# Four held x row tiles per group of layer 1 in place of three, a ring of eight in the node stage, one end signal per series of fetches

### What is the reference?

```python
h = relu(layernorm(x))
deg = segment_sum(ones, src)                      # per node
dis = where(deg > 0, deg ** -0.5, 0)
w = dis[src] * edge_weight * dis[dst];  w = where(src == dst, 0, w)
x = x + segment_sum(w[:, None] * h[dst], src) + (dis * dis)[:, None] * h      # layer 1
h = relu(layernorm(x))
filt = silu(edge_attr_50 @ We1 + be1) @ We2 + be2
agg = segment_sum(h[src] * filt, dst)
x = x + h + silu(agg @ Wn1 + bn1) @ Wn2 + bn2                                 # layer 2
```

### Which lines change?

X_AT names four tiles of each group in place of three, so 152 raw x tiles are held in place of 114, and 38 fewer gathers are made from g_table (one in each group but the first and the tail). The ring of x groups in the node stage has 8 places in place of 12, and statistics run 6 groups ahead in place of 7. A batch of fetches after the coefficients has 8 tiles in place of 6; the first 50 are as before; so 30 are left for after the last coefficients in place of 10. Of each series of fetches only the last one raises the signal that GpSimd waits for. The splitting of the bias b2e into bf16 terms moves from GpSimd at the end of the node stage to VectorE at the end of layer 1. In layer 1 the row numbers of group 0 are picked per unit of five tiles, and the zeroing stores of m_table are issued after both spreads of a group.

```diff
@@ -31,7 +31,7 @@
 K = 10
 NG = T // K
 PAIRS = K // 2
-RING = 12
+RING = 8
 OUT_RING = 4
 SUMS_RING = 8
 BATCH = 4
@@ -39,12 +39,12 @@
 PACE = 1
 UNIT = 5
 UNITS = K // UNIT
-AHEAD = 7
-X_AT = (4, 8, 9)
-X_RUNS = ((4, 0, 1), (8, 1, 2))
+AHEAD = 6
+X_AT = (3, 4, 8, 9)
+X_RUNS = ((3, 0, 2), (8, 2, 2))
 XT = len(X_AT)
 X_TILES = (NG - 1) * XT
-X_EARLY, X_LATE, X_BATCH = 46, 4, 6
+X_EARLY, X_LATE, X_BATCH = 46, 4, 8
 DEEP = 16
 ZW = 132
 EPS = 1e-5
@@ -232,15 +232,16 @@
             def pool_program(self, pool):
 
                 pool_steps.eng = pool
-                at = X_EARLY + X_LATE
+                at, batches = X_EARLY + X_LATE, 2
                 for g in range(0, NG, BATCH):
                     many, b = min(BATCH, NG - g), g % RING
-                    pool.wait_ge(x_rows_asked, min(at, X_TILES))
+                    pool.wait_ge(x_rows_asked, batches)
                     self.coefficients(nc.gpsimd, pool_steps, g, b, b // BATCH, many, K, P, "both" if g else "shift")
                     if g + BATCH < NG:
-                        fetch_x_rows(pool, at, X_BATCH)
+                        batches += fetch_x_rows(pool, at, X_BATCH)
                         at += X_BATCH
-                self.coefficients(nc.gpsimd, pool_steps, NG, NG % RING, RING // BATCH - 1, 1, 1, TAIL)
+                slot = (NG % RING // BATCH + 1) % (RING // BATCH)
+                self.coefficients(nc.gpsimd, pool_steps, NG, NG % RING, slot, 1, 1, TAIL)
                 fetch_x_rows(pool, at, X_TILES)
 
         def node_group_ahead(g, i, b, m):
@@ -264,11 +265,14 @@
 
         def fetch_x_rows(pool, at, many):
 
-            for which in range(at, min(at + many, X_TILES)):
+            end = min(at + many, X_TILES)
+            for which in range(at, end):
                 col = (1 + which // XT) * K + X_AT[which % XT]
+                asked = {"engine_sem": x_rows_asked} if which == end - 1 else {}
                 pool.indirect_dma_start(x_rows[:, which, :], None, x[:, :],
-                                        bass.IndirectOffsetOnAxis(dst_i[:, col:col + 1], axis=0),
-                                        engine_sem=x_rows_asked).then_inc(x_rows_in, 16)
+                                        bass.IndirectOffsetOnAxis(dst_i[:, col:col + 1], axis=0), **asked
+                                        ).then_inc(x_rows_in, 16)
+            return at < end
 
         nodes_1_stack = ctx.enter_context(ExitStack())
         nodes_1 = LayernormNodes(nodes_1_stack, "_n1", x, None, dis_all, AHEAD)
@@ -360,7 +364,7 @@
                 pool_steps.eng = pool
                 pool.wait_ge(edges_in, 16 * 6)
                 fetch_x_rows(pool, 0, X_EARLY)
-                pool.wait_ge(x_rows_asked, X_EARLY)
+                pool.wait_ge(x_rows_asked, 1)
                 nodes_1.coefficients(nc.gpsimd, pool_steps, 0, 0, 0, BATCH, K, P, "scale")
                 fetch_x_rows(pool, X_EARLY, X_LATE)
 
@@ -484,7 +488,6 @@
             gt, zt = buf("gt", [P, OUT_RING, K, D]), buf("zt", [P, OUT_RING, K, ZW])
             s_now = buf("s_now", [P, OUT_RING, K])
             xt, g_ready = nodes_1.rows, flag("g_ready")
-            rest, term = buf("rest", [3 * Q, D]), buf("term", [3 * Q, D])
             z_ready = flag("z_ready")
             fill_set = flag("fill_set2")
             block = ph.enter_context(nc.Block())
@@ -530,16 +533,6 @@
             def _(pool):
                 nodes_1.pool_program(pool)
                 pool.wait_ge(x_rows_in, 16 * X_TILES)
-                pool.wait_ge(weights_in, 16 * 8)
-                pool_steps.link(nc.gpsimd.tensor_copy(rest[:, :], b2e[:, :]))
-                for quadrant in range(3):
-                    pool_steps.link(nc.gpsimd.tensor_copy(b2e_terms[:, 0:D], rest[:, :]))
-                    for at in range(quadrant + 1, 3):
-                        later = slice(at * Q, (at + 1) * Q)
-                        pool_steps.link(nc.gpsimd.tensor_copy(term[later, :], b2e_terms[later, 0:D]))
-                        pool_steps.link(nc.gpsimd.tensor_tensor(rest[later, :], rest[later, :], term[later, :],
-                                                                ALU.subtract))
-                pool_steps.link(nc.gpsimd.tensor_copy(b2e_terms[:, D:2 * D], b2e_terms[:, 0:D]))
 
             @block.scalar
             def _(act):
@@ -578,6 +571,7 @@
                 dup, detour = buf("dup", [P, K]), buf("detour", [P, K])
                 head_p = [bank(f"head_p{k}", FIRST) for k in range(UNITS)]
                 rest_p = [bank(f"rest_p{k}", D) for k in range(UNITS)]
+                rest, term = (ph.enter_context(nc.sbuf_tensor(f"{n}_1", [3 * Q, D], F32)) for n in ("rest", "term"))
                 x_spread = buf("x_spread", [P, 2, XT * P], I32)
                 x_hot, x_main = buf("x_hot", [P, XT * P]), buf("x_main", [P, XT * P])
                 x_r, x_dis, x_dis_terms = buf("x_r", [P, NG, XT]), buf("x_dis", [P, 2, XT]), buf("x_dis_terms", [P, XT, T + 1], BF16)
@@ -653,7 +647,8 @@
                             sp.dma_start(spread[:, b, at:at + many],
                                          src_by_tile[bass.ds(g * (K * P) + at, many)].partition_broadcast(P)
                                          ).then_inc(spread_in[b], 16)
-                            if tiles == K:
+                        if tiles == K:
+                            for k in range(UNITS):
                                 sp.dma_start(rows(m_table)[:, bass.ds(g * K + k * UNIT, UNIT), :],
                                              zeros[:, 0:UNIT * D].rearrange("p (k d) -> p k d", d=D)).then_inc(cleared, 16)
 
@@ -683,8 +678,10 @@
                                 gather(g + 1, 1 - b, 0, units(size(g + 1)[0])[0], size(g + 1)[1])
                             pool.wait_ge(sums_added, g * (K * 16) + (k * UNIT * 16 + 16))
                             pool.sem_inc(added, 1)
-                            if k == 0:
-                                pool.wait_ge(rows_picked, g + 1)
+                            if isinstance(g, int) and g == 0:
+                                pool.wait_ge(rows_picked, k + 1)
+                            elif k == 0:
+                                pool.wait_ge(rows_picked, g + UNITS)
                             pool.wait_ge(sums_ready, g * UNITS + (k + UNITS + 1))
                             pool.sem_inc(waited, 1)
                             for j in unit:
@@ -733,21 +730,25 @@
                                 accum_out=dup[0:n, j:j + 1])
                         last.then_inc(compared, 1)
 
-                    def pick_rows(g, b, tiles, n):
-
-                        dve.wait_ge(compared, g * UNITS + (len(units(tiles)) + 2 * UNITS))
-                        mine, many, way = key[0:n, b, 0:tiles], dup[0:n, 0:tiles], detour[0:n, 0:tiles]
-                        steps.link(nc.vector.tensor_tensor(way, spare_rows[0:n, 0:tiles], mine, ALU.subtract))
+                    def pick_rows(g, b, js, n, to):
+
+                        dve.wait_ge(compared, to)
+                        at = slice(js[0], js[-1] + 1)
+                        mine, many, way = key[0:n, b, at], dup[0:n, at], detour[0:n, at]
+                        steps.link(nc.vector.tensor_tensor(way, spare_rows[0:n, at], mine, ALU.subtract))
                         steps.link(nc.vector.scalar_tensor_tensor(out=way, in0=many, scalar=1.0, in1=way,
                                                                   op0=ALU.is_gt, op1=ALU.mult))
                         dve.wait_ge(added, g * UNITS + (UNITS + 1))
-                        nc.vector.tensor_tensor(sums_at[0:n, b, 0:tiles], mine, way, ALU.add).then_inc(rows_picked, 1)
+                        nc.vector.tensor_tensor(sums_at[0:n, b, at], mine, way, ALU.add).then_inc(rows_picked, 1)
 
                     def edges(g, i, b, tiles, n):
                         stage_keys(g, i, b, tiles, n)
                         for k, unit in enumerate(units(tiles)):
                             compare(g, b, k, unit, n)
-                        pick_rows(g, b, tiles, n)
+                            if isinstance(g, int) and g == 0:
+                                pick_rows(g, b, unit, n, 2 * UNITS + k + 1)
+                        if not isinstance(g, int) or g > 0:
+                            pick_rows(g, b, range(tiles), n, g * UNITS + (len(units(tiles)) + 2 * UNITS))
 
                     def x_positions():
 
@@ -799,7 +800,7 @@
                                 dve.wait_ge(gathered[b][k], arrived(g, i, b, k))
                             stage_indices(g + 2, b, *size(g + 2))
                         if size(g + 1)[0]:
-                            dve.wait_ge(rows_picked, g + 1)
+                            dve.wait_ge(rows_picked, g + UNITS)
                             edges(g + 1, i + b, 1 - b, *size(g + 1))
                         if with_x(g + 2):
                             x_edges(g + 2, i + 1, b)
@@ -811,6 +812,16 @@
                     dve.wait_ge(x_rows_in, 16 * X_TILES)
```

(10 more changed lines are left out.)

### What does the profiler show before the change?

How to read it: one execution, slowest core, us unless ns; L and a number is a source line. 1 busy time by engine, 2 the same in 40 slices (tenths; PEclk the granted TensorE clock), 3 DMA queues, 4 the chain that set the end, 5 groups by cost and what they waited for, 6 DMA issues and landing times. The chain is left out here.

```text
span 3105.4 us, 38267 instructions
## 1 busy us (share of the span) xinstructions
PE 1535.2 (49%) x7069; PEld 1228.2 (40%) x7069; DVE 1781.7 (57%) x7599; ACT 986.4 (32%) x2441; POOL 2349.0 (76%) x2046
## 2 busy tenths in 40 slices
PE   5400044444445454544265565555555655556397
PEld 3200034343434343434144444444444444444396
DVE  9879666666766676666254444444445445545154
ACT  7468501010101000010144333333333333433264
POOL 9876668888888888888677777777777777777596
PEclk9855567677766767676576666666666666665699
DMA  3079845555555555554354454444544445454399
GB/s 137 20 291 413 309 71 90 98 87 98 89 99 87 98 90 95 90 93 74 76 122 95 95 99 97 97 95 97 108 102 96 102 98 110 105 103 101 72 415 396
DMA packets 262154, 396.91 MB, mean 128 GB/s; under 512 B 40425, under 2 KB 191489, under 8 KB 262017
## 3 DMA queue, kind: packets, MB, share of 16 engines
q1 hardware_dynamic: 124416, 291.52, 26.9%
q0 software_dynamic: 137600, 104.17, 26.4%
HBM read 214.32 MB, written 170.72 MB: 124 GB/s over the span
## 5 line engine op out<-in xcount | busy, mean ns | idle before, releaser
L1045 POOL DMA_INDIRECT m_table<-sums,sums_at x391 | 629.3, 1609 | 273.5 <-DMA m_table<-sums,sums_at 120.4
L691 POOL DMA_INDIRECT z_table<-sums,sums_at x391 | 623.0, 1593 | 138.6 <-issue 118.3
L864 PE MATMUL head_p<-got,same 128*128 128x128 f32 x2186 | 355.5, 338 | 292.7 <-DMA got<-g_table,gather_at 292.7
L1024 POOL DMA_INDIRECT got<-z_table,gather_at x391 | 391.3, 1001 | 122.6 <-issue 118.0
L864 PEld LDWEIGHTS head_p<-got,same 128*128 128x128 f32 x2186 | 351.5, 253 | 322.0 <-issue 271.1
L874 PE MATMUL dis_p<-dis_all,x_hot 128*128 128x391 f32 x228 | 158.0, 864 | 556.0 <-DVE x_hot L777 556.0
L1268 PE MATMUL pair_sums<-same,message 128*128 128x256 f32 x390 | 203.9, 619 | 458.7 <-DVE message L1130 458.7
L674 POOL DMA_INDIRECT got<-g_table,gather_at x277 | 287.6, 1038 | 84.5 <-issue 84.2
L874 PEld LDWEIGHTS dis_p<-dis_all,x_hot 128*128 128x128 f32 x228 | 70.0, 327 | 611.3 <-DVE x_hot L777 563.4
L1268 PEld LDWEIGHTS pair_sums<-same,message 128*128 128x128 f32 x390 | 84.6, 270 | 558.2 <-issue 513.9
L1130 DVE TENSOR_TENSOR message<-normed,filter_p 128x256 f32<-128x256 f32 x196 | 82.2, 419 | 303.9 <-PE filter_p L1252 199.6
(11 more groups left out here) (173 smaller groups left out, 3657.6 us busy)
## 6 DMA issues: line engine op xcount, KB each, us to landing
z_table<-zt SPq DMA_DIRECT2D x39, 660.0 KB, 11.2
zr<-z_table SPq DMA_DIRECT2D x39, 660.0 KB, 6.9
rows_n<-in_x SPq DMA_DIRECT2D x39, 640.0 KB, 9.7
g_table<-gt SPq DMA_DIRECT2D x39, 640.0 KB, 8.1
spread<-in_src_by_tile SPq DMA_DIRECT2D x78, 320.0 KB, 3.8
m_table<-zeros SPq DMA_DIRECT2D x78, 320.0 KB, 4.2
spread<-in_dst_by_tile SPq DMA_DIRECT2D x195, 128.0 KB, 3.2
mn<-m_table SPq DMA_DIRECT2D x39, 640.0 KB, 12.2
```

The costliest lines, as they stand in the source:

```text
L691: pool.indirect_dma_start(z_table[:, :], bass.IndirectOffsetOnAxis(sums_at[0:n, b, j:j + 1], axis=0), sums[0:n, b, j, :], None, compute_op ...
L864: last = nc.tensor.matmul(to, same[0:n, b, k, at:at + n], got[0:n, b, unit[later], :], start=(later == m), stop=(later == len(unit) - 1))
L1024: pool.indirect_dma_start(got[0:n, b, j, :], None, z_table[:, :], bass.IndirectOffsetOnAxis(gather_at[0:n, b, j:j + 1], axis=0)).then_inc( ...
L1045: pool.indirect_dma_start(m_table[:, :], bass.IndirectOffsetOnAxis(sums_at[0:n, b, j:j + 1], axis=0), sums[0:n, b, j, :], None, compute_op ...
```

### How long did it take before?

| | |
|---|---|
| median of 3 runs | 3078.97 us (3077.84 to 3080.35) |
| the profiled execution's own time | 3107.15 us |
| its span | 3105.4 us |
| busy: POOL (GpSimd) / DVE (VectorE) / PE (TensorE) / ACT (ScalarE) | 76% / 57% / 49% / 32% |
| L691 z_table<-sums (scatter-add of layer 1) | x391, 1593 ns each |
| L674 got<-g_table (gather of layer 1) | x277, 1038 ns each |
| L269 x_rows<-in_x (fetch of raw x) | x114, 1780 ns each |
| L874 dis_p<-dis_all (lookup of dis, matmul) | x228, 864 ns each |
| rows_n<-in_x (load of a group of x), issue to landing | x39, 640 KB, 9.7 us |
| z_table<-zt (store of a group), issue to landing | x39, 660 KB, 11.2 us |

### Faster or slower?

The edit saved 1.2% of the run time.

The kernel took 3046.22 us (median of four runs, 3043.53 to 3050.67) against 3079.66 us for the kernel before (four runs, 3077.84 to 3094.42): a ratio of 0.9882, with a 95% interval of 0.985 to 0.9915, or 33 us less. The profiled execution took 3047.04 us, its span is 3045.3 us.

A forecast was written before the change was run, and what follows sets the result against it. The prediction took GpSimd to bound layer 1's edge loop and full DMA engines the node stage. It summed 3079 - 51 + 31 + 1 = 3060 us, range 3042 to 3082.

The forecast's parts named there:

- Layer 1 gains 1.35 us per group, 51 us in all: Layer 1 edge loop: one gather fewer per group takes 1.35 us off GpSimd, over 38 groups, minus 51 us.
- The ring of eight costs about 9 us: Node stage: four groups fewer loaded beforehand cost 6 us; statistics rows asked for later cost a few us.
- way to the other side: Node stage: load, statistics and combine cycle at 7.2 us per group, adding some 65 us, 3115 us; slower given 0.16.
- Eighteen more fetches inside the stage: Node stage: 18 more row fetches are about 3 us of transfer, bringing GpSimd level with the DMA engines.
- Twenty more fetches behind the last coefficients: Node stage end: 30 fetches in place of 10, 1.3 us apart, cost 26 us, of which about 19 show.
- GpSimd's bias steps: Node stage end: these 4 us, now moved to VectorE, were held to lie under the last stores.
- The end signal brings nothing: Fetch series: sharing one signal gives nothing, as the gap is 0.3 us with or without a signal each.
- The start of layer 1 costs 1 us: Layer 1 start: a lookup and wider compares more, minus an earlier spread, change it by 1 us.
- Layer 2 is not touched: Layer 2: no term in the prediction, whose sum holds only layer 1, the node stage and the layer's start.
- minus 51, plus 31 and plus 1: The summed terms: layer 1 gathers minus 51 us, node stage plus 31, start of layer 1 plus 1.

The follow-up runs named there:

- the pad alone: Kernel before plus 198 one-column memsets on VectorE at the end of layer 1, moving its layer 2 loop from instruction 1143 to 1341: 3020.63 against 3075.09 us, 0.9825.

### Why the forecast time held and its reasons did not

**The main cause of the gain is that VectorE's loop of layer 2 came to lie elsewhere in its instruction stream.** Before, each turn of that loop of 247 instructions came with about five instruction packets of 8 KB, and with some 6 us plus 2 us in which VectorE stood still with nothing to wait for (108.7 and 36.2 us in 17 turns). The change shortened the code ahead of the loop by 58 instructions, and the stalls vanished (5.7 us in all, and 7 packets in place of 86 in 1200 us). Nothing of the intended change is needed for this: 198 idle memsets ahead of the loop took the kernel before from 3075.09 to 3020.63 us, and 16 of them did it too (3027.64 against 3089.86 on another chip). And 58 such memsets in the changed kernel, which put the loop back to its old place, took it to 3114.95 us, 1.2% slower than the kernel before (3075.09). That the idle time is the fetching of instructions rests on the packets that come and go with it (98 in layer 2 where it stalls, 14 where it does not).

The Trainium skill, page "Runtime: NRT & Kernel Launch", section "Instruction fetch mechanics", says that a taken branch whose target has left the small window of fetched instructions must wait for a fetch. The stalls and the packets bear this out in kind. It gives blocks of 256 instructions and room for two; by that a loop of 247 instructions spans two blocks at most and would fit anywhere, and here it stalled at one start of the five tried, 1143; so the page's rule for the size does not hold in this case. The packets that show are of 8192 bytes, half of the page's block.

The books, from traces of ordinary executions (the kernel before with the shared signal alone, and the kernel after): up to the first gather of layer 1, 349.6 and 406.5 us, plus 57; from there to the first gather of layer 2, 1141.9 and 1108.6, minus 33; from there to the end, 1584.5 and 1530.2, minus 54. The sum is minus 31, and the timed difference is minus 33. Without the 54 us of layer 2 the kernel would have come out some 25 us slower than before, near 3100 us (an estimate from these stages) and outside the forecast range of 3042 to 3082.

- *Layer 1 gains 1.35 us per group, 51 us in all.* It gained 33. The mechanism was right: GpSimd was full before (its busy time and gaps fill 701 of 700 us) and is full after, with one gather of 1.35 us less per group. The size was off, since the other indirect DMAs got slower: a scatter-add went from 1591 to 1630 ns and a gather from 1039 to 1062, so ten and six of them take back 0.39 + 0.14 of the 1.35 us per group, and 0.82 x 38 is 31 us. The ring has no part in this: in the kernel before with the ring of eight alone a scatter-add took 1591 ns. The median scatter-add is 1577 ns in both; those over 1700 ns went from 13 of 246 to 35 of 255.

  In the trace after, the scatter-adds that fall together with VectorE's compares for the row numbers (junk<-spread,key,before) last about 0.15 us longer than the others, and before 0.03 us. That is one sign that VectorE's work holds up GpSimd's DMA instructions. Another stands in the degree stage of every trace, where some work of VectorE goes with much slower ones: a fetch takes 2.36 us while VectorE makes its one-hot tiles (hot_q, hot_r), from about 22 to 120 us, and mostly 0.95 to 1.3 us from then on. VectorE is not idle then: from 122 to 138 us it is busy for 15.76 of 16 us, with statistics first, and in the node stage (240 to 270 us) for 28.16 of 30 us beside fetches of 0.95 to 1.3 us. So it is the kind of its work that would count, and not its being busy; TensorE and ScalarE end their one-hot work within 3 us of VectorE, and no run parts the three. The Trainium skill, page "SBUF — State Buffer", section "SBUF: two separate sides", has a rule of this kind, that VectorE's operations in a two-port mode keep GpSimd from writing descriptors. The trace agrees in so far as one kind of VectorE's work goes with fetches of 2.36 us and another with 0.95 us; which of these operations use two ports, no run here shows. That it is the new meeting of the two that slowed the scatter-adds was read from the trace and not tried by itself.
- *The ring of eight costs about 9 us: four loads more in the full stretch and a few us of late rows.* This is the term that was most off among those priced: it measured about 31 us. The ring alone took the kernel from 3075.09 to 3105.89 us, and the last coefficients came 32 us later. The DMA engines' share of 1.02 in the trace before was read as full engines that set the pace, so that asking later costs little. But the share was 1.02 at 411 GB/s and, with the ring of eight, still 0.99 at 360 GB/s. The forecast's way to the other side named the mechanism: a load is asked for only when a group is done, and two groups later its statistics are wanted, so load, statistics and combine close a cycle. It put 7.2 us per group by taking the old 9.7 us for a load, (9.7 + 4.7) / 2; the load fell to 6.5 us, for which the same sum gives 5.6, and the cycle settled at 5.73 us against 4.97. The forecast gave this as the case against itself, with 65 us, and it was the case, at about half the size. Eighteen more fetches inside the stage were priced at 3 us: with them the last coefficients came 34 us later, so they added 2.
- *Twenty more fetches behind the last coefficients show with 19 of their 26 us.* They show with nearly all. From the first of these fetches to the first gather of layer 1 it took 26.7 us before and 49.5 after, 23 more: the fetches added 25, and what follows the last of them gave back 2.4. The forecast held that GpSimd's bias steps lay under the last stores, and that was its error here. GpSimd's chain set the end of the stage before, too: in the kernel with the ring alone the last store was issued 26 us later, but GpSimd's chain and the next block's start came 32 us later, and the 6.32 us from the last bias step to that start stayed to the digit. So the steps moved to VectorE, some 4 us, had been on the path; that they are what gave back the 2.4 us was not tried by itself.
- *The end signal brings nothing.* Right: the shared signal alone measured 1.0015 (0.9997 to 1.0032).
- *The start of layer 1 costs 1 us.* This was not measured by itself.
- *Layer 2 is not touched.* This is the step that failed, and it was not even written down: the forecast's sum ended with layer 1. The row that would have warned was in the trace before: VectorE idle on "issue" for 108.7 us in 17 turns, ahead of one line of layer 2.

So plus 57, minus 33 and minus 54 gave 3046 us, inside the range of 3042 to 3082 around 3060. That the direction and the range held is luck: they held by a gain that was not foreseen, where the forecast had minus 51, plus 31 and plus 1. By its own terms the change loses time: 3114.95 against 3075.09 us with both loops in the old place, 40 us; and with neither loop stalling the ratios to the kernel before, 0.9882 for the change and 0.9825 for the pad alone, leave 0.6%, some 18 us (two sessions, so the less certain figure).

### What carries over to other kernels?

Before crediting a change, look where its time went by stages, and in untouched stages look for idle time put down to "issue" and for packets of the instruction queue in each turn of a loop: a shift of 16 instructions was worth about 2% of the time here. Compare variants with the loops at equal places, or pad until the stalls are gone in both. A busy share near 1 on the DMA engines did not mean their highest rate here: watch the GB/s, and count how many groups lie between the request of a load and its first use before cutting a ring.

### What did the runs show of the hardware that was not expected?

- A loop of 247 instructions on VectorE came with 98 instruction packets of 8192 bytes in layer 2 and with stalls in each turn when it started at instruction 1143 of the program, and with 14 packets and no stalls when it started at 1085, 1159, 1213 or 1341. It cost the kernel before 54 us; in the changed kernel it made layer 2 longer by 61 us (1417.0 against 1356.0).
- An indirect fetch on GpSimd took 2.36 us while VectorE made one-hot tiles, and 0.95 us beside VectorE's statistics, with VectorE as busy. In two of eight traces one such fetch, in the midst of the series, took 64.75 or 72.66 us, until 0.7 or 0.5 us after the last one-hot tile; it came once with 22 fetches done and once with 18, and in no other trace. Its cause stays open.
- The DMA engines showed a share of 1.02 at 411 GB/s and of 0.99 at 360 GB/s. With the shorter ring a load of 640 KB landed in 6.5 us in place of 9.6, while the stage took 15% longer per group.
